# K weights into free ring slots, the last two x tiles added by VectorE, and the FFN weights loaded last, at the end of the first stage of an eight-core transformer layer

**Profiler page.** The page is one execution under the profiler, slowest core; times in us unless marked ns, Lnnn a source line. Parts: engine busy times, 40 slices in busy tenths (PEclk is TensorE's granted clock), DMA queues, the critical chain, the costliest instruction groups (busy, mean ns, idle before and its releaser), DMA issues.

```text
span 1965.3 us, 23417 instructions; the slowest of 8 cores (1940.0 to 1965.3 us)
## 1 busy us (share of the span) xinstructions
PE 1659.0 (84%) x8118; PEld 791.0 (40%) x8266; DVE 886.8 (45%) x1699; ACT 705.6 (36%) x1066; POOL 205.8 (10%) x256
## 2 busy tenths in 40 slices
PE   2899997832799996898998999999999994289997
PEld 1444443311344443444544444444444442144443
DVE  4799995776122226256433332542222446511222
ACT  4899995238211134301333221430011101622112
POOL 2222221112010013000000000000000000300002
PEclk9999999875899997898999999999999997599999
DMA  8976762590166659800001010680054222173445
GB/s 240 284 238 230 256 232 54 102 192 33 55 103 109 111 133 215 188 1 1 33 12 37 8 43 1 129 139 1 1 87 85 43 44 54 43 244 60 82 86 86
DMA packets 69458, 201.15 MB, mean 102 GB/s; under 512 B 4644, under 2 KB 4708, under 8 KB 69344
## 3 DMA queue, kind: packets, MB, share of 16 engines
q0 software_dynamic: 40960, 94.76, 27.6%
q1 hardware_dynamic: 28384, 104.89, 16.0%
HBM read 228.97 MB, written 33.59 MB: 134 GB/s over the span
## 4 chain that ended last, share of the span: by engine, by line
PE 66%; ACT 10%; DMA 7%; DVE 6%; issue 5%; ACTq 3%; DVEq 1%; SPq 0%; POOL 0%; POOLq 0%
PE v_h1ps L1008 11%; PE v_h2ps L1020 10%; PE mlp_a L1694 6%; PE ab_bank L1529 5%; PE mlp_a L1682 5%; ACT scr_s L432 4%; ACT scr_s L427 3%; PE ab_bank L1567 3%; PE mlp_a L1708 3%; PE ab_bank L1473 3%; PE ab_bank L1423 3%; PE mlp_r L1708 3%; PE ab_big L1454 3%; PE ab_bank L1480 3%; PE ab_bank L1542 2%
## 5 line engine op out<-in xcount | busy, mean ns | idle before, releaser
L513 PE MATMUL yps<-ring,diag 128*128 128x512 f32 x448 | 204.0, 608 | 29.7 <-POOL diag L393 29.7
L1020 PE MATMUL v_h2ps<-m_w,m_h1q 128*128 128x512 bf16 x1000 | 221.1, 379 | 1.3
L1008 PE MATMUL v_h1ps<-m_sel_fm,m_w 128*128 128x512 bf16 x1006 | 221.0, 379 | 0.9
L957 ACT ACTIVATE m_h1q<-v_h1ps,fb_s 128x512 bf16<-128x512 f32 x128 | 87.8, 688 | 294.3 <-PE v_h1ps L1008 294.3
L933 DVE TENSOR_TENSOR m_acc<-v_h2ps,m_acc 128x512 f32<-128x512 f32 x96 | 66.3, 692 | 263.0 <-PE v_h2ps L1020 263.0
L590 DVE SCALAR_TENSOR_TENSOR scr_v<-ring,wvs_bc 128x1024 bf16<-128x1024 f32 x128 | 153.4, 1217 | 0.6 <-DMA ring<-x_all 0.3
L1020 PEld LDWEIGHTS v_h2ps<-m_w,m_h1q 128*128 128x128 bf16 x1024 | 100.2, 98 | 120.8
L1008 PEld LDWEIGHTS v_h1ps<-m_sel_fm,m_w 128*128 128x128 bf16 x1024 | 100.1, 98 | 120.4
L1666 ACT ACTIVATE gate_prod<-mlp_a 128x512 bf16<-128x512 f32 x64 | 38.2, 598 | 272.2 <-PE mlp_a L1682 272.0
L513 PEld LDWEIGHTS yps<-ring,diag 128*128 128x128 f32 x448 | 84.5, 194 | 127.3 <-issue 127.3
L1682 PE MATMUL mlp_a<-xln_fm,wg_buf 128*128 128x512 bf16 x502 | 111.6, 379 | 3.1 <-ACT gate_prod L1666 2.6
(11 more groups left out here) (263 smaller groups left out, 2257.2 us busy)
## 6 DMA issues: line engine op xcount, KB each, us to landing
ring<-x_all SPq DMA_DIRECT2D x64, 1024.0 KB, 7.3
m_w<-fW POOLq DMA_DIRECT2D x16, 2048.0 KB, 15.4
x_tok<-x_all POOLq DMA_DIRECT2D x16, 512.0 KB, 7.7
y_dram<-x_tok SPq DMA_DIRECT2D x4, 2048.0 KB, 23.6
x_tok<-y_dram SPq DMA_DIRECT2D x16, 512.0 KB, 4.3
x_tok<-y_dram POOLq DMA_DIRECT2D x16, 512.0 KB, 5.3
out<-x_tok SPq DMA_DIRECT2D x4, 2048.0 KB, 21.7
m_sel_tok<-sel_dram SPq DMA_DIRECT2D x8, 514.0 KB, 5.9
```

What stands on the lines that cost most here:

```text
L513: ii = t.matmul(yps[tt % 2][:, h * 512:(h + 1) * 512], lhsT=diag_of(n), rhs=x_tile(n)[:, h * 512:(h + 1) * 512], start=(n % B == 0), stop= ...
L957: s.activation(out=h1q[:, ft * D + h * 512:ft * D + (h + 1) * 512], in_=h1ps[n % 4][:, :], func=AF.Gelu_apprx_tanh, bias=fb1_s[:, q * 8 + ...
L1008: ii = t.matmul(h1ps[n % 4][:, :], lhsT=w1[:, dt * D + ft * P:dt * D + (ft + 1) * P], rhs=sel_fm[:, dt * D + h * 512:dt * D + (h + 1) * 51 ...
L1020: ii = t.matmul(h2ps[m % 4][:, :], lhsT=h1q[:, ff * D + rt * P:ff * D + (rt + 1) * P], rhs=w2[:, ff * D + h * 512:ff * D + (h + 1) * 512], ...
```

**Old kernel.**

| what | value |
|---|---|
| time, median of 3 | 1960.49 us (1955.18 to 1962.06) |
| the profiled execution | 1966.91 us, span 1965.3 us on its slowest core (cores 1940.0 to 1965.3) |
| PE busy | 1659.0 us, 84% of the span |
| DVE busy | 886.8 us, 45% |
| ACT busy | 705.6 us, 36% |
| POOL busy | 205.8 us, 10% |

**Reference program.**

```python
x = L0_attn_a_x                                   # (8, 2048, 1024) f32
x = x + attn_a(layernorm(x), Wq, Wk, Wv)
x = x + ffn(layernorm(x), w_router, W1, b1, W2, b2)
...
def attn_a(x, Wq, Wk, Wv):                        # the stage of the change
    Q, K, V = x @ Wq, x @ Wk, x @ Wv
    m = einsum('btd,bt->td', K, V.sum(-1))        # sums over the batch
    s_t = 0.96875 * s_(t-1) + m_t                 # scan over tokens, from m[1:]
    S = concat([states[:1], states]).reshape(-1, T).T
    return S[None] * Q
def ffn(x, w_router, W1, b1, W2, b2):             # what follows it
    scores = x @ w_router                         # the top half of the tokens
    ...                                           # goes through gelu(x W1 + b1) W2 + b2
```

**Patch.** K weights go to 64 KiB of the arena, into ring slots that the last tile does not use, and are loaded while the last tile of stage one is still worked on; the scan buffer moves to where the K weights were. The first three of four column groups of the first K product are made before the last tile of y is ready. x of the two tiles that belong to c = 7 is loaded early into other free ring slots, and VectorE adds it. VectorE also takes the statistics of the last tile (two bn_stats and one bn_aggr) in place of ScalarE. The loads of the FFN weights W1 and W2 are issued behind all additions.

```diff
--- before.py
+++ after.py
@@ -93,9 +93,11 @@
     [('a_prod', 16), ('ab_tmm0', 36)],
     [('a_xadd0', 64), ('ab_wk_ld', 16), ('ab_wd0', 16)],
     [('a_xadd1', 64), ('ab_wo_ld', 16), ('ab_wg1', 16)],
-    [('a_xadd2', 64), ('ab_wq_ld', 16), ('ab_wu1', 16)],
-    [('a_xadd3', 64)],
-    [('a_tstat', 16), ('ab_tev0', 36)],
+    [('a_xadd2', 48), ('ab_wq_ld', 16), ('ab_wu1', 16)],
+    [('a_xadd3', 48)],
+    [('a_xlast', 32)],
+    [('a_xsum', 2)],
+    [('a_tstat', 15), ('ab_tev0', 36)],
     [('ab_tmm1', 40)],
     [('ab_tev1', 40)],
     [('ab_wmm0', 16)],
@@ -308,10 +310,11 @@
         wv32 = at_kib('wv32', (P, ND * D), F32, 0)
         y_fm = at_kib('y_fm', (P, ND * T), BF16, 0)
         wq16 = at_kib('wq16', (P, ND * D), BF16, 32)
-        wk16 = at_kib('wk16', (P, ND * D), BF16, 32)
+        wk16 = at_kib('wk16', (P, ND * D), BF16, 64)
+        x_last = at_kib('x_last', (P, 2 * D), F32, 48)
         ring = at_kib('ring', (P, 2 * NSLOT * D), F32, 48)
         wvd = at_kib('wvd', (P, D), F32, 32)
-        s_fm = at_kib('s_fm', (P, 2 * T), F32, 66)
+        s_fm = at_kib('s_fm', (P, 2 * T), F32, 32)
         decay = at_kib('decay', (P, T), F32, 100)
         wvs_bc = at_kib('wvs_bc', (P, D), F32, 112)
         ownln = at_kib('ownln', (P, D), BF16, 116)
@@ -371,6 +374,11 @@
                 k = u % NSLOT
                 s.dma_start(out=ring[:, 2 * k * D:2 * (k + 1) * D].rearrange('p (q d) -> p q d', q=2),
                             in_=x_all[bi:bi + 2, tt * P:(tt + 1) * P, :].rearrange('b p d -> p b d')).then_inc(sem(f'a_ld{k}'), 16)
+            s.wait_ge(sem('a_ymm'), at('a_ymm', ymm_no(4 * (NT - 2) + 1)))
+            s.wait_ge(sem('a_ownln'), at('a_ownln', NT - 1))
+            for side in range(2):
+                tt = ND - 1 + side * (NT // 2)
+                s.dma_start(out=x_last[:, side * D:(side + 1) * D], in_=x_all[0, tt * P:(tt + 1) * P, :]).then_inc(sem('a_xlast'), 16)
 
         @blk.gpsimd
         def attn_a_gpsimd(g):
@@ -392,14 +400,16 @@
                         g.wait_ge(sem('a_ymm'), at('a_ymm', ymm_no(unit_of(n - B))))
                     g.tensor_scalar(out=diag_of(n), in0=cS['ident32'][:, :], scalar1=coef[:, n:n + 1], scalar2=1.0,
                                     op0=ALU.mult, op1=ALU.mult).then_inc(sem('a_diag'), 1)
-            g.wait_ge(sem('a_qmm'), at('a_qmm', NT))
-            g.dma_start(out=wk16[:, :].rearrange('p (k n) -> p k n', k=ND),
-                        in_=wD['aWk'].rearrange('(k p) n -> p k n', p=P)).then_inc(sem('a_wk'), 16)
+                if gi == NGRP - 2:
+                    g.wait_ge(sem('a_ymm'), at('a_ymm', ymm_no(4 * (NT - 2) + 3)))
+                    g.wait_ge(sem('a_z'), at('a_z', NT - 1))
+                    g.dma_start(out=wk16[:, :].rearrange('p (k n) -> p k n', k=ND),
+                                in_=wD['aWk'].rearrange('(k p) n -> p k n', p=P)).then_inc(sem('a_wk'), 16)
             g.wait_ge(sem('a_ytr'), at('a_ytr', NT))
             g.dma_start(out=r_bcs[0][:, :], in_=wD['f_router'][0, :].partition_broadcast(P)).then_inc(sem('v0_ldr'), 16)
             g.dma_start(out=b2_bcs[0][:, :], in_=wD['fb2'][0, :].partition_broadcast(P)).then_inc(sem('v0_ldb2'), 16)
             g.dma_start(out=fb1_s[:, :], in_=wD['fb1']).then_inc(sem('ld_fb1'), 16)
-            for i in range(NT):
+            for i in range(NT - 2):
                 c, side = divmod(i, 2)
                 tt = c + side * (NT // 2)
                 g.wait_ge(sem('a_prod'), at('a_prod', i + 1))
@@ -407,12 +417,11 @@
                     g.wait_ge(sem(f'a_xadd{i % 4}'), at(f'a_xadd{i % 4}', 16 * (i // 4)))
                 g.dma_start(out=x_tok[:, tt * D:(tt + 1) * D], in_=x_all[0, tt * P:(tt + 1) * P, :],
                             accum_op=ALU.add).then_inc(sem(f'a_xadd{i % 4}'), 16)
-                if i == 7:
-                    g.dma_start(out=mod_buf[0]['w1'][:, :].rearrange('p (k n) -> p k n', k=ND),
-                                in_=wD['fW1'].rearrange('(k p) n -> p k n', p=P)[:, :, 0:D]).then_inc(sem('v0_ldw1'), 16)
-                if i == 11:
-                    g.dma_start(out=mod_buf[0]['w2'][:, :].rearrange('p (k n) -> p k n', k=ND),
-                                in_=wD['fW2'].rearrange('(k p) n -> p k n', p=P)[:, 0:ND, :]).then_inc(sem('v0_ldw2'), 16)
+            g.wait_ge(sem('a_xsum'), at('a_xsum', 2))
+            g.dma_start(out=mod_buf[0]['w1'][:, :].rearrange('p (k n) -> p k n', k=ND),
+                        in_=wD['fW1'].rearrange('(k p) n -> p k n', p=P)[:, :, 0:D]).then_inc(sem('v0_ldw1'), 16)
+            g.dma_start(out=mod_buf[0]['w2'][:, :].rearrange('p (k n) -> p k n', k=ND),
+                        in_=wD['fW2'].rearrange('(k p) n -> p k n', p=P)[:, 0:ND, :]).then_inc(sem('v0_ldw2'), 16)
 
         @blk.scalar
         def attn_a_scalar(s):
@@ -479,10 +488,13 @@
             z_scale(NT - 1)
             q_evict(NT - 2)
             q_evict(NT - 1)
-            for i in range(NT):
+            for i in range(NT - 1):
                 c, side = divmod(i, 2)
                 tt = c + side * (NT // 2)
-                s.wait_ge(sem(f'a_xadd{i % 4}'), at(f'a_xadd{i % 4}', 16 * (i // 4 + 1)))
+                if i == NT - 2:
+                    s.wait_ge(sem('a_xsum'), at('a_xsum', 1))
+                else:
+                    s.wait_ge(sem(f'a_xadd{i % 4}'), at(f'a_xadd{i % 4}', 16 * (i // 4 + 1)))
                 if i == 0:
                     s.drain()
                 s.activation(out=scr_s[:, 0:D], in_=x_tok[:, tt * D:(tt + 1) * D], func=AF.Identity, scale=1.0 / (32.0 * D),
@@ -556,20 +568,27 @@
                 y_transpose(tt - 1)
             y_rows(2 * NT - 1)
             own_transpose(NT - 1)
-            own_project(NT - 1)
-            y_transpose(NT - 1)
-            t.wait_ge(sem('a_yev'), at('a_yev', NT))
-            t.wait_ge(sem('a_qev'), at('a_qev', NT))
-            t.wait_ge(sem('a_wk'), at('a_wk', 16))
-            for c in range(ND):
-                if c >= 2:
-                    t.wait_ge(sem('a_scan'), at('a_scan', c - 1))
-                for nq in range(4):
+
+            def k_products(c, nqs):
+                for nq in nqs:
                     for dt in range(ND):
                         ii = t.matmul(mps[c % 2][:, nq * 512:(nq + 1) * 512], lhsT=wk16[:, dt * D + c * P:dt * D + (c + 1) * P],
                                       rhs=y_fm[:, dt * T + nq * 512:dt * T + (nq + 1) * 512],
                                       start=(dt == 0), stop=(dt == ND - 1))
-                ii.then_inc(sem('a_mmm'), 1)
+                return ii
+
+            own_project(NT - 1)
+            y_transpose(NT - 1)
+            t.wait_ge(sem('a_wk'), at('a_wk', 16))
+            t.wait_ge(sem('a_yev'), at('a_yev', NT - 1))
+            k_products(0, (0, 1, 2))
+            t.wait_ge(sem('a_yev'), at('a_yev', NT))
+            k_products(0, (3,)).then_inc(sem('a_mmm'), 1)
+            t.wait_ge(sem('a_qev'), at('a_qev', NT))
+            for c in range(1, ND):
+                if c >= 2:
+                    t.wait_ge(sem('a_scan'), at('a_scan', c - 1))
+                k_products(c, range(4)).then_inc(sem('a_mmm'), 1)
 
         @blk.vector
         def attn_a_vector(v):
@@ -689,11 +708,24 @@
                     tt = c + side * (NT // 2)
                     v.tensor_tensor(out=x_tok[:, tt * D:(tt + 1) * D], in0=x_tok[:, tt * D:(tt + 1) * D],
                                     in1=sc[:, side::2], op=ALU.mult).then_inc(sem('a_prod'), 1)
-                if c >= 1:
+                if 1 <= c < ND - 1:
                     router_dot(2 * c - 2)
                     router_dot(2 * c - 1)
-            router_dot(NT - 2)
-            router_dot(NT - 1)
+            v.wait_ge(sem('a_xlast'), at('a_xlast', 32))
+            v.drain()
+            for side in range(2):
+                tt = ND - 1 + side * (NT // 2)
+                v.tensor_tensor(out=x_tok[:, tt * D:(tt + 1) * D], in0=x_tok[:, tt * D:(tt + 1) * D],
+                                in1=x_last[:, side * D:(side + 1) * D], op=ALU.add).then_inc(sem('a_xsum'), 1)
+            v.drain()
+            router_dot(NT - 4)
+            router_dot(NT - 3)
+            bn_tile_hook(v, NT - 1)
+            router_dot_tile(v, 0, ND - 1, NT - 2)
+            router_dot_tile(v, 0, NT - 1, NT - 1)
+            v.bn_aggr(ag2[:, 2 * NT - 2:2 * NT], bn12[:, 12 * (NT - 1):12 * NT])
+            v.drain()
+            v.tensor_scalar(out=ag2[:, 2 * NT - 2:2 * NT - 1], in0=ag2[:, 2 * NT - 2:2 * NT - 1], scalar1=1.0 / 32.0, scalar2=None, op0=ALU.mult)
 
     def bn_tile_hook(v, tt):
         v.drain()
@@ -848,7 +880,7 @@
         @blk.vector
         def mod_vector(v):
             if inv == 0:
-                v.wait_ge(sem('a_tstat'), at('a_tstat', NT))
+                v.wait_ge(sem('a_tstat'), at('a_tstat', NT - 1))
             v.drain()
             v.tensor_scalar(out=m_rec[:, :], in0=ag2[:, 1::2], scalar1=1e-05, scalar2=None, op0=ALU.add)
             v.drain()
```

**Estimate beforehand.** The prediction took the unoverlapped K load and router row to bound the end of stage one, and VectorE the loop and tail. Savings of 16.5, 4.8 and 2.8 us sum to 24 us: 1937 us, range 1930 to 1946.

**After the run.** Faster: a run takes 1.1% less time than it did.

The changed kernel takes 1938.61 us (median of 4, 1935.24 to 1940.16), the kernel before 1961.28 us beside it: a ratio of 0.9885, 95% interval 0.9862 to 0.9907, or 22.7 us less (interval 18 to 27 us). The profiled execution took 1940.16 us, span 1938.6 us on its slowest core, core 6.

What follows compares the result with a forecast made beforehand.

Steps and rivals of the forecast that it cites:

- The wait for the K weights: End of stage one: K load issued some 20 us earlier, ending before TensorE is free, router row then gating; 16.5 us saved.
- The wait in the loop over the eight blocks of K columns: At c = 6 additions wait behind the FFN weights for 3.43 and 1.33 us; moving those loads saves 4.8 us.
- The tail, from the last scan to the ranking: From last multiplication to ranking, VectorE doing additions and statistics takes 11.9 us instead of 14.7; 2.8 us saved.
- The FFN weights behind everything: FFN loads, about 20 us each, end before the ranking's last scatters need the queue and long before the first FFN product.
- The strongest way to no gain: FFN loads ahead of scatters delay last scatter and first FFN product some 20 us: 1957 us; within 0.5% given 0.05.

**Why the prediction was right.**

The forecast was 24 us less, from three places; the kernel got 22.7 us faster in the timed runs, and the traces show 25.5 us in the same places, as means over the cores. The main cause is the load of the K weights: it used to be issued when the last tile was done and held TensorE for 17 us, and now runs behind the last tile. With the load alone put back to its old moment, from the start of the last y products (TensorE's sum of the last tile, where stage one ends) to the first scan are 31.9 us instead of 13.2, that is 18.7 of the 25.5, and the kernel is only 0.48% (0.26 to 0.70%) faster than before instead of 1.15% (0.93 to 1.38%). So the mechanism that the forecast gave was right; the sizes were each somewhat off, and how near the sum came is in part luck.

- **The wait for the K weights, forecast 16.5 us, measured 18.1.** The load takes as long as before (16.3 us, 16.8 before) but is issued 20 us earlier, at 312.1 on the slowest core, and has landed before TensorE is free there at 332. Two sizes were off, in the same direction. The first K product was taken from its row in the trace of the kernel before, 8.66 us, which holds a slower clock: after 17 us of idling the granted clock was 0.81 of full speed over the first product, and with no idle time it is 1.00 and the product takes 6.92 us. Kept busy with products that nobody reads while it waited for the late load, TensorE was through with it, counted to the first scan, in 7.1 to 7.2 us on seven of eight cores, against 8.5 to 9.6 us with TensorE idle, so this is the clock and not the load; on the eighth, where TensorE was idle for 2.94 us after all, the granted clock fell to 0.50 and it took 10.1 us. And the router row (the other input that the first scan needs) was given 7 us, for which there was no row, and the place of the last to arrive; it took 3.7 us on the slowest core and at most 4.3 on the others. It is still nearly a tie: the first scan waits for TensorE on five cores, by 0.2 or 0.3 us, and for VectorE on three. Of the 18.1 us, 16.2 are the earlier start of the first K product and 1.8 the clock. Of the 16.2, 1.2 come from making three quarters of that product before the last tile of y is ready, which the forecast did not price: with the product whole it starts 7.2 us behind the last y products instead of 5.9.
- **The wait in the loop over the eight blocks of K columns, forecast 4.8 us, measured 5.2.** The size was right; the cause was put too wide, and the place one block too late. The wait was put down to both FFN loads and to the block c = 6; the dot products that wait are those with the 9th and 10th addition, at the end of block c = 5, and W1 alone, issued behind the 8th addition in the same queue, is enough to make them wait. With W1 alone put back between the additions, the way from the first to the last scan is 70.4 us instead of 64.6, and VectorE waits 4.5 to 7.1 us, depending on the core, for just these two additions.
- **The tail, from the last scan to the ranking, forecast 2.8 us, measured 2.3** (3.1 on the slowest core). The count of VectorE's work, 11.9 us from the last multiplication, came out at 11.6. The mean is smaller because the slowest core had the longest tail before: the way over the DMA and ScalarE took 17.6 to 19.5 us, depending on the core, where VectorE's takes 16.3 or 16.4 on all of them. With the last additions given back to the DMA and all statistics to ScalarE it takes 17.9, so 1.5 us come from VectorE's part. The other 0.8 most likely come from W2, which no longer sits ahead of the 13th to 16th addition; that was not tried alone.
- **The FFN weights behind everything cost nothing.** Their loads, W1 and W2, are now issued behind all additions. The strongest way to no gain was that they take longer than before, hold up the scatters on the same queue and push the first FFN product back. Issued together, they land after 18.2 and 28.9 us on the slowest core, both within 30 us, where the forecast allowed 20 us for each in turn, and 41 us before the first FFN product. That product starts 61.9 us after the ranking, 62.6 before.
- **The size in the end.** From the first FFN product on everything runs 25 to 27 us earlier. The three terms were read from one core of the kernel before, the slowest, core 4. On that core the parts got 18.8, 5.1 and 3.2 us shorter, 27.1 in sum, 3 us more than forecast: each term was too small where it was read. That the sum came within 1.5 us of the means and within 1.3 us of the timed 22.7 is luck in part: the other cores had less to lose, and the timed difference, with its interval of 18 to 27 us, fell below the 25.2 us of the traces.

The Trainium skill, in "TensorE: Matmul & The Clock Gate", section "Wait — 56ns, not 53.3ns?", gives N / 2.4 GHz plus about 2.5 ns from the start of one product to the next at full clock. By it 32 products of 512 columns make 6.90 us, an estimate. The trace agrees with 6.92.

The Trainium skill, in "DMA: Bandwidth & Descriptors", section "Anatomy of one DMA — SWDGE (gpsimd) path", gives a fit of 2.0 us plus bytes / 436e3 for a DMA issued by GpSimd: an estimate of 3.2 us for the 512 KB of the router row. The measured 3.7 us lie nearer to it than to the 7 us of the forecast; the additions, which carry the same bytes, take 6.6 us, so the fit does not hold for them.

**What to carry to other kernels.**

A weight load that waits for its place at the border of two phases is paid twice, once for the wait and once for the clock that falls meanwhile; look for buffers that the last iteration of the phase does not use. When a wait is taken away, size what comes behind it by rows at full clock, not by the row right after the wait. And on a queue that serves both small transfers with a consumer and large ones for later, a large one holds up whoever comes next (here an addition landed after 14.8 us, where the additions take 6.6 in the median without it): put it behind the last small one, after counting how far off its own consumer is.

**What the runs showed of the hardware.**

- 17 us without products took the granted clock to 0.60 in that stretch and 0.81 over the next 9 us, that is, part of both at 1.2 GHz. Short idle times behind 15 us of dense products went either way: behind 2.94 us on one core the granted clock was 0.50, 1.2 GHz, for at least 355 to 358 us (10.1 us to the scan instead of 7.2), behind 2.86 us on another, in the same execution, it stayed at 1.00, and so it did behind 0.47 us.
- DMAs of equal size and queue differ: in the changed kernel 512 KB of plain broadcast landed in 3.7 to 4.3 us on the eight cores, 512 KB added onto SBUF in 6.1 to 6.9 us, the medians of the cores. In another run the broadcast took 4.9 to 6.4 us.
- One 2 MB load issued on a queue ahead of two 512 KB additions kept their consumer waiting for 4.5 to 7.1 us; with the load behind them it waited for neither. Two 2 MB loads issued within 1 us of each other landed after 18.2 and 28.9 us.
- The 2 MB load of the K weights with a cast from f32 to bf16 took 14.4 to 16.3 us on the eight cores of the changed kernel. Issued late it took 14.3 to 18.1 us with TensorE idle and 14.1 to 19.0 with TensorE kept busy: in one execution the same load differs by up to a third from core to core.
